# Attention's mask and tables beside the convolution buffers; first batch normalised amid the additions; leading steps project first, turn second

## The edit

The four tables and the mask move to columns 14336 and up of SCR, which no buffer of the convolution uses. SyncE loads the tables after the attention weights, ahead of most of the experts' weights, and GpSimd makes the mask ahead of `root(2)`. In `mix(1)` VectorE normalises batch 0 (`front(0, 0)`) after the sixth addition, and the eight pairs are turned into banks in the order 7, 2, 3, 4, 5, 6, 0, 1; TensorE starts on attention after five additions, not eight, ScalarE and the load of wo after one. In the step b = -1 each projection stands ahead of the turning of the head group before it, the K turning likewise behind the `rope` on VectorE, and for batch 0 alone the third projection goes to bank 2, not 3, and waits for one `rope` less.

```diff
@@ -108,6 +108,8 @@
         cnt_i = sb("cnt_i", [P, 2 * E], I32)
 
         CONSTS = 15
+
+        X_BANK = [tuple(range(8)), (7, 2, 3, 4, 5, 6, 0, 1)]
         ENDS = 2 * TMAX + 1
         PACKED = 2 * TMAX + 1 + E
 
@@ -206,11 +208,6 @@
 
 
         o = 0
-        cos_s = carve(SCR, o, HD); o += HD
-        sin_s = carve(SCR, o, HD); o += HD
-        lnw_s = carve(SCR, o, D); o += D
-        fflnw_s = carve(SCR, o, D); o += D
-        maskneg = carve(SCR, o, P); o += P
         XD = carve(SCR, o, 4, D); o += 4 * D
         Hd = carve(SCR, o, D); o += D
         hT = carve(SCR, o, 2, P); o += 2 * P
@@ -226,6 +223,14 @@
         o += 2048
         PT = [carve(SCR, o + 512 * par, 4, P) for par in range(2)]; o += 1024
         OT = carve(SCR, o, 16, P); o += 16 * P
+
+        assert o >= 14336
+        cos_s = carve(SCR, o, HD); o += HD
+        sin_s = carve(SCR, o, HD); o += HD
+        lnw_s = carve(SCR, o, D); o += D
+        fflnw_s = carve(SCR, o, D); o += D
+        maskneg = carve(SCR, o, P); o += P
+        assert o <= 16384
         mx = [carve(SCR, o + 8 * i, 2, 4) for i in range(2)]; o += 16
         nbias = [carve(SCR, o + 8 * i, 2, 4) for i in range(2)]; o += 16
         rs = [carve(SCR, o + 8 * i, 2, 4) for i in range(2)]; o += 16
@@ -354,6 +359,12 @@
         def there(b):
             return not isinstance(b, int) or 0 <= b < NB
 
+        def first_batch(p):
+            return isinstance(p, int) and p == 0
+
+        def q_bank(p, c):
+            return 2 if c in (0, 4) or first_batch(p) and c == 2 else 3
+
         def tally(offsets):
 
 
@@ -414,6 +425,10 @@
                     sp.dma_start(WK, blocks(wk)).then_inc(wr_in, 16)
                     sp.dma_start(WQ, blocks(wq)).then_inc(wr_in, 16)
                     sp.dma_start(WV, blocks(wv)).then_inc(wr_in, 16)
+                    sp.dma_start(cos_s, cos).then_inc(d_in, 16)
+                    sp.dma_start(sin_s, sin).then_inc(d_in, 16)
+                    sp.dma_start(lnw_s, lnw.partition_broadcast(P)).then_inc(d_in, 16)
+                    sp.dma_start(fflnw_s, fflnw.partition_broadcast(P)).then_inc(d_in, 16)
                 def one_expert(e):
 
                     def of(w, rows=P):
@@ -515,11 +530,7 @@
                     .then_inc(x_back[q], 16)
             mix(1)
 
-            sp.wait_ge(x_done, 16)
-            sp.dma_start(cos_s, cos).then_inc(d_in, 16)
-            sp.dma_start(sin_s, sin).then_inc(d_in, 16)
-            sp.dma_start(lnw_s, lnw.partition_broadcast(P)).then_inc(d_in, 16)
-            sp.dma_start(fflnw_s, fflnw.partition_broadcast(P)).then_inc(d_in, 16)
+            sp.wait_ge(x_done, 8 + 1)
             sp.dma_start(WO, wo.rearrange("(t p) n -> p t n", p=P)).then_inc(wo_in, 16)
             with sp.Fori(0, NB - 1) as b:
                 stream_out1(b)
@@ -699,13 +710,12 @@
             for g4 in range(4):
                 scatter(0, g4, 4, POS0[g4 % 2], HR0[g4 % 2], scattered0[g4 % 2], range(TOPK[0]))
             moe(0)
-            root(2)
-            mix(1)
-            pool.wait_ge(x_done, 16)
             g.memset(maskneg, 0.0).then_inc(consts, 1)
             pool.wait_ge(consts, CONSTS + 1)
             g.affine_select(out=maskneg, in_=maskneg, compare_op=ALU.is_ge, fill=-1e30, base=0,
                             pattern=[[-1, P]], channel_multiplier=1).then_inc(consts, 1)
+            root(2)
+            mix(1)
             root(3)
 
             def body(b):
@@ -852,7 +862,7 @@
             moe(0)
             act.wait_ge(moe_done[0], 1)
             mix(1)
-            act.wait_ge(x_done, 16)
+            act.wait_ge(x_done, 8 + 1)
 
             def body(b):
                 for i in range(4):
@@ -966,7 +976,7 @@
                 pe.wait_ge(dl_ready, 2 + 32 * (n + 1))
                 for p in range(8):
                     for q in range(4):
-                        ins = tr(PS[:, p, q * P:(q + 1) * P], dT[:, q % 2, 2 * p + q // 2, :], ident[:])
+                        ins = tr(PS[:, X_BANK[n][p], q * P:(q + 1) * P], dT[:, q % 2, 2 * p + q // 2, :], ident[:])
                     ins.then_inc(dt_full, 1)
 
             def rank(n, nb, bank, cols, full):
@@ -1128,10 +1138,12 @@
                 elif c == 4:
                     need(pe, wo_taken, p - 1)
                 else:
-                    pe.wait_ge(rope_taken, p * 5 + (c if c < 4 else 4))
+                    pe.wait_ge(rope_taken, p * 5 + (c if c < 4 else 4) - (1 if first_batch(p) and c < 4 else 0))
+                if first_batch(p) and c == 4:
+                    pe.wait_ge(rope_taken, 3)
                 w = WK if c == 0 else WV if c == 5 else WQ[:, :, (c - 1) * 512:c * 512]
                 for k in range(2):
-                    ins = mm(PS[:, 2 if c in (0, 4) else 3, :], hT[:, k, :], w[:, k, :], start=(k == 0), stop=(k == 1))
+                    ins = mm(PS[:, q_bank(p, c), :], hT[:, k, :], w[:, k, :], start=(k == 0), stop=(k == 1))
                 ins.then_inc(proj_full, 1)
 
             def q_t(b, i, p):
@@ -1209,7 +1221,7 @@
             moe(0)
             pe.wait_ge(moe_done[0], 1)
             mix(1)
-            pe.wait_ge(x_done, 16)
+            pe.wait_ge(x_done, 8 + 5)
             pe.wait_ge(wr_in, 48)
             pe.wait_ge(misc_in, 32)
 
@@ -1218,13 +1230,16 @@
                     prev = b if i else b - 1
                     coming = b + 1 if i else b
                     before = b if i > 1 else b - 1
+                    leading = isinstance(b, int) and b < 0
+                    if isinstance(b, int) and b == 0 and i == 0:
+                        pe.wait_ge(x_done, 16)
                     if there(b):
                         score(b, i)
                     if i == 0 and there(b + 1):
                         side_turn(b, 1, Hd, h_ready[1], b + 2, 2)
                     if there(before):
                         pv(b, i)
-                    if there(coming):
+                    if there(coming) and not leading:
                         q_t(b, i, coming)
                     if i == 0 and there(b + 1):
                         pe.wait_ge(side_taken, side(b, 1))
@@ -1243,6 +1258,8 @@
                         pe.wait_ge(wo_in, 16)
                     if i in (1, 2) and there(b - 1):
                         w_o(b, i - 1)
+                    if there(coming) and leading:
+                        q_t(b, i, coming)
                     if there(prev):
                         p_t(b, i)
             steps(pe, body)
@@ -1375,13 +1392,17 @@
                     if p < 8:
                         dve.wait_ge(dt_full, 8 * n + p + 1)
                         xp = X[:, 2 * p:2 * p + 2, :].rearrange("p b l -> p (b l)")
-                        v.tensor_tensor(xp, xp, PS[:, p, :], ALU.add).then_inc(x_done, 1)
+                        v.tensor_tensor(xp, xp, PS[:, X_BANK[n][p], :], ALU.add).then_inc(x_done, 1)
                     if p:
                         dve.wait_ge(x_done, 8 * n + p)
                         stats(2 * p - 2)
                         stats(2 * p - 1)
                     if p == 2:
                         ln_roots(2 * n + 1, 0, 4)
+                    if p == 5 and n:
+                        ch.link(v.memset(mcum[:, 0, :], 0.0))
+                        dve.wait_ge(d_in, 64)
+                        front(0, 0)
                 ahead()
                 ln_roots(2 * n + 1, 4, NB)
 
@@ -1589,7 +1610,7 @@
                 dve.wait_ge(proj_full, p * 6 + (n + 1 if n < 4 else 6))
 
                 need(dve, rp_ready, p * 5 + (n - 1 if n > 1 else 0))
-                bank = PS[:, 2 if n in (0, 4) else 3, :]
+                bank = PS[:, q_bank(p, n), :]
                 ps = bank.rearrange("p (h a d) -> p h a d", h=8, a=2)
                 dst = (Qr[:, (n - 1) * 512:n * 512] if n else KA).rearrange("p (h d) -> p h d", h=8)
                 bt = Bt[n % 2].rearrange("p (h a d) -> p h a d", h=8, a=2)
@@ -1656,18 +1677,16 @@
             ffn0()
             moe(0)
             mix(1, lambda: None)
-            ch.link(v.memset(mcum[:, 0, :], 0.0))
-            dve.wait_ge(d_in, 64)
             dve.wait_ge(consts, CONSTS + 2)
-            front(0, 0)
 
             def body(b):
                 for i in range(4):
                     prev = b if i else b - 1
                     coming = b + 1 if i else b
+                    leading = isinstance(b, int) and b < 0
                     if there(b):
                         masked(b, i)
-                    if there(coming):
+                    if there(coming) and not leading:
                         k_t(b, i)
                     if i == 2 and there(b - 2):
                         dve.wait_ge(side_taken, side(b, 4))
@@ -1678,6 +1697,8 @@
                         rope(b + 1, 0)
                     if there(b + 1):
                         rope(b + 1, i + 1)
+                    if there(coming) and leading:
+                        k_t(b, i)
                     if i == 1 and there(b - 2):
                         dve.wait_ge(side_taken, side(b, 3))
```

## The computation

```python
x = x + _L0_xattn_ref(_layernorm(x), L0_xattn_k, fside_S2_0, ctx_2048, ctx_2048, 8)
x = x + _L0_ffn_ref(_layernorm(x), ...)                       # 16 experts, top 2, one shared
x = x + _L1_xattn_ref(ctx_2048, ctx_2048, _layernorm(x), L1_xattn_ssm_kernel, L1_xattn_D, 8)
x = x + _L1_ffn_ref(_layernorm(x), ...)

def _L1_ffn_ref(x, ...):                                      # x: 16 batches x 128 rows x 256
    h = _rms(x, ln_w)
    q = (h @ wq).reshape(B, S, 32, 64)
    k = (h @ wk).reshape(B, S, 8, 64)
    v = (h @ wv).reshape(B, S, 8, 64)
    q, k = _rope(q, k)                                        # q*cos + rot(q)*sin
    ...
    scores = einsum(q, k) / 8                                 # causal mask, softmax, times v
    x = x + o @ wo
    ...                                                       # 16 experts, top 4
    return x + moe
```

## Baseline

| what | value |
|---|---|
| time, median of 3 runs | 1421.59 us (1420.95 to 1427.4) |
| the profiled execution: own time, span | 1426.6 us, 1425.0 us |
| mean granted TensorE clock | 0.924 of full speed |
| busy, share of the span | PE 85%, VectorE 61%, GpSimd 47%, ScalarE 36% |
| chain that ended last, by engine | PE 76%, DVE 9%, issue 5%, DMA 4%, ACT 2% |

### Profiler output for the unedited kernel

The page is one execution under the profiler, slowest core; times in us unless marked ns, Lnnn a source line. Parts: engine busy times, 40 slices in busy tenths (PEclk is TensorE's granted clock), DMA queues, the critical chain, the costliest instruction groups (busy, mean ns, idle before and its releaser), DMA issues.

```text
span 1425.0 us, 25213 instructions
## 1 busy us (share of the span) xinstructions
PE 1214.4 (85%) x5472; PEld 739.4 (52%) x5473; DVE 864.4 (61%) x3028; ACT 513.9 (36%) x1765; POOL 676.5 (47%) x551
## 2 busy tenths in 40 slices
PE   4996996999289847999999999999999639999992
PEld 2443563666144424566666665566666415555551
DVE  6988443344558847787777777777777323333332
ACT  3000220333110004655555555555556213333331
POOL 5772242455357433455545554555554314545451
PEclk9998888999779969999999999999999759999996
DMA  8346125566844120000000000000000444555557
GB/s 271 109 133 199 47 78 136 86 101 99 226 138 125 46 68 1 5 17 13 18 19 19 19 16 15 19 19 19 19 20 21 157 94 77 87 88 87 89 86 207
DMA packets 100484, 110.27 MB, mean 77 GB/s; under 512 B 9313, under 2 KB 96225, under 8 KB 100193
## 3 DMA queue, kind: packets, MB, share of 16 engines
q1 hardware_dynamic: 77792, 79.54, 18.6%
q0 software_dynamic: 21216, 28.93, 12.5%
q10 hardware_dynamic: 1440, 1.40, 0.5%
HBM read 65.69 MB, written 48.34 MB: 80 GB/s over the span
## 4 chain that ended last, share of the span: by engine, by line
PE 76%; DVE 9%; issue 5%; DMA 4%; ACT 2%; SPq 2%; POOL 1%; DVEq 0%; POOLq 0%; ACTq 0%
PE PS L1073 14%; PE PS L1134 11%; PE PS L940 8%; PE PS L1190 7%; PE PS L1109 7%; PE PS L1167 4%; PE PS L939 4%; PE PS L1157 3%; PE PS L1179 3%; PE PS L1040 3%; PE PS L1143 2%; DVE SCR L1616 2%; PE PS L1065 2%; PE PS L1082 2%; PE PS L1028 2%
## 5 line engine op out<-in xcount | busy, mean ns | idle before, releaser
L654 POOL DMA_INDIRECT stream<-SCR,row_tokens x114 | 176.9, 1552 | 207.9 <-ACT SCR L806 169.6
L1134 PE MATMUL PS<-WREG,SCR 128*128 128x512 f32 x384 | 196.2, 639 | 29.6 <-DVE X L1639 29.0
L1073 PE MATMUL PS<-WREG,SCR 128*128 x472 | 207.6, 562 | 8.9 <-issue 4.7
L819 ACT ACTIVATE SCR<-SCR 128x128 f32<-128x128 f32 x512 | 198.1, 392 | 21.2 <-DVE SCR L1620 21.0
L637 POOL DMA_INDIRECT rows_by_expert<-SCR,POS x96 | 95.1, 990 | 144.8 <-DVE POS L1426 111.2
L693 POOL TENSOR_TENSOR SCR<-SCR 128x512 f32<-128x512 f32 x128 | 136.3, 1086 | 45.2 <-DVE SCR L1630 45.2
L1549 DVE COPY SCR<-PS 128x256 f32<-128x256 f32 (+1 forms) x116 | 49.1, 423 | 177.2 <-PE PS L1082 177.2
L685 POOL TENSOR_TENSOR SCR<-SCR 128x512 f32<-128x512 f32 x64 | 81.4, 1272 | 114.2 <-DVE SCR L1601 113.9
L1616 DVE CUSTOM_DVE_ANT_0 SCR<-PS,SCR 128x128 f32<-128x128 f32 x512 | 117.6, 283 | 14.4 <-PE PS L1157 13.9
L1073 PEld LDWEIGHTS PS<-WREG,SCR 128*128 128x128 f32 x472 | 81.0, 191 | 82.2 <-issue 65.4
L1134 PEld LDWEIGHTS PS<-WREG,SCR 128*128 128x128 f32 x384 | 69.9, 202 | 94.8 <-issue 53.3
(11 more groups left out here) (185 smaller groups left out, 2158.6 us busy)
## 6 DMA issues: line engine op xcount, KB each, us to landing
SCR<-rows_by_expert SPq DMA_DIRECT2D x120, 136.5 KB, 2.1
WREG<-in_w SPq DMA_DIRECT2D x32, 256.0 KB, 3.0
WREG<-in_gu SPq DMA_DIRECT2D x16, 352.0 KB
stream<-zrow SPq DMA_DIRECT2D x2, 2176.0 KB, 12.3
WOR<-toeplitz SPq DMA_DIRECT2D x32, 128.0 KB, 2.1
X<-stream SPq DMA_DIRECT2D x8, 512.0 KB, 7.1
SCR<-stream SPq DMA_DIRECT2D x8, 512.0 KB, 8.0
WREG<-in_w SPq DMA_DIRECT2D x2, 2048.0 KB, 11.2
```

What stands on the lines that cost most here:

```text
L654: g.indirect_dma_start(out=acc[n][u][:, :], out_offset=bass.IndirectOffsetOnAxis(ap=ids[u][:], axis=0), in_=yt[u], in_offset=None, compute ...
L819: ins = a.activation(s, s, ACT.Exp, bias=nbias[i % 2][:, par, q:q + 1], scale=HD ** -0.5, accum_out=rs[i % 2][:, par, q:q + 1])
L1073: ins = mm(PS[:, 2 + u, 0:2 * inter], xTt[u][:, k, :], up[:, k, ds(e, 1), :].rearrange("p e j -> p (e j)"), start=(k == 0), stop=(k == 1))
L1134: ins = mm(PS[:, 2 if c in (0, 4) else 3, :], hT[:, k, :], w[:, k, :], start=(k == 0), stop=(k == 1))
```

## Timing with the edit

Run time went down by 0.75%.

| | before | after |
|---|---|---|
| median of 8 runs, us | 1423.29 (1420.95 to 1427.43) | 1413.62 (1406.33 to 1416.99) |
| the profiled execution: own time, span, us | 1426.6, 1425.0 | 1407.32, 1405.7 |

The ratio is 0.9925, with a 95% interval of 0.9899 to 0.995: faster by 10.7 us, between 7 and 14. Timed again beside its parts, against other runs of the kernel before, the same kernel came out at 0.9882 (0.9849 to 0.9914), 16.8 us. The ratios in this document are those of the record and not quotients of two medians (1413.62 by 1423.29 would be 0.9932, 9.7 us); each such quotient lies inside the interval that stands with its ratio.

What follows compares the result with a forecast made beforehand. The prediction took a chain of waits at the start of attention, with no engine full, as the bound; first score 12.9 us earlier and lead kept, so 1421.6 minus 13 gives 1408.5 us, range 1404 to 1414.5.

Steps and rivals of the forecast that it cites:

- the chain that was shortened: Start of attention, no engine full: late `front`, then half-speed projections waiting for `rope`, GpSimd addition and turn, first score at 544.38.
- The batch is normalised 7.9 us sooner, behind the sixth pair: Convolution's end: `front` moved behind the sixth pair has the normalised batch ready near 506.8, 7.9 us earlier.
- GpSimd's two roots of 2.27 us and two additions then hold the first turn: Leading step of attention: GpSimd's roots and 1.27 us additions put the first turn near 519.3, not 525.10, 5.8 us earlier.
- From the first turn to the first score 12.2 us: Leading step: a projection, near 3 us, and the wait around it leave the chain; first score near 531.5, 12.9 us earlier.
- From there attention runs as before: After the first score: TensorE nearly full at full clock, what follows anchored to attention's end, so the 12.9 us lead stays.
- The two steps: Start of attention: earlier `front`, 7.9 us, and third projection no longer waiting, together first score 12.9 us earlier.
- The way to the other side: First scores: clock stays at half, some 36 matmul passes at 0.8 us cost 14 us, 1423 us; slower by over 0.5%: 0.03.

## Afterwards

### Why the prediction came out as it did

**The cause.** The kernel became faster, ratio 0.9925 (0.9899 to 0.995), about 10.7 us, and 0.9882 when timed again, because in the leading step of attention TensorE now projects the next group while the last one is rotated and added, in place of waiting for it. With this new order alone the kernel took 1413.14 us, ratio 0.9919: as much as the first measurement of the whole. It shortened the way from the first turned group to the first score from 19.3 us to 8.1. In the kernel before, TensorE stands still twice on that way, until GpSimd has added the next group (the last numbers in brackets), and goes on at half clock each time:

```profile
531.86 1.11 PE L1143 MATMUL PS<-ident,SCR 128*128 128x128 f32 x4 [2.78 <-POOL SCR L685]
...
538.75 1.12 PE L1143 MATMUL PS<-ident,SCR 128*128 128x128 f32 x4 [2.88 <-POOL SCR L685]
```

With the new order one wait of 0.90 us is left of these 5.66; the third projection, 2.85 us, is done before the first turn; and the other turns and projections run at full clock, some 3.6 us less for the same work. These are the 11.2 us. The early normalising of batch 0, with the tables and the mask out of the way, gave nothing measurable alone: ratios 0.9997 and 0.9999 in two sets of 12 runs, with intervals that leave room for some 3 us either way. Both together shortened the stretch from the convolution's last turns to the first score from 49.3 us to 34.4 and 32.2 in two traces.

**Forecast and measured time.** 1408.5 us was forecast, 13 us under the kernel before; 1413.62 was measured, inside the range of 1404 to 1414.5, 9.7 us under the median beside it. The direction and the chain that was shortened stand. That the sum comes so near is partly luck: more was won ahead of the first score than forecast, and part of it was lost in attention, where nothing had been set down. Step by step:

- *The batch is normalised 7.9 us sooner, behind the sixth pair.* It was 8.3 us, from 19.6 to 11.3 after the start of the last turns. Right.
- *GpSimd's two roots of 2.27 us and two additions then hold the first turn, which comes 5.8 us sooner.* It came 6.0 us sooner, 24.1 us after the start of the last turns against 30.1, and with the roots moved behind those additions it came 3.2 us sooner still (ratio 0.9839, interval 0.981 to 0.9869, against 0.9882, 0.9849 to 0.9914, for the changed kernel timed beside it). Right, and shown as the cause. The Trainium skill (Perfetto Trace Analysis, GPSIMD Engine Instruction) advises to time GpSimd "by the start-to-start spacing of consecutive instructions"; here the two roots start at 504.54 and 506.77, 2.23 us apart, against a shown span of 2.27, so the sum holds by either.
- *From the first turn to the first score 12.2 us, where 19.3 stood.* This term was mis-sized: 10.4 and 8.1 us in the two traces of the changed kernel. Of the 7.1 us that the forecast took off, it named a projection of near 3 us and one wait. The projection left the way as forecast, but both waits for GpSimd did, 2.78 and 2.88 us, and in their place stands one of 0.63 or 0.90 for VectorE. And part of the work became faster: in the shorter trace the clock is full from before the first turn, four turns take 0.66 us in place of 1.12, and in both the last pair of projections takes 3.70 in place of 4.57. So 14.9 and 17.1 us were won to the first score, not 12.9.
- *From there attention runs as before, TensorE nearly full and at full clock, so the lead stays.* This step failed in part. TensorE was not at full clock all through attention even in the kernel before: it had nine falls to half there, 30.7 us in all. Attention, from the first score to the end of the last, took 567.4 us in the first trace of the changed kernel and 564.5 in the second, where the kernel before has 564.9 twice. It follows the granted clock: with 30.7 us at half it took 564.5 to 564.9 (the kernel before twice, the changed kernel once, and once with the later roots), with 34.1 565.8 (the new order alone), with 37.5 567.4, and with 41.0 569.4 and 569.3 (the early normalising alone). From the last turns to the end of the span 11.8 and 16.6 us were won (918.2 and 913.4 against 930.0, the mean of two), as behind attention 0.6 and 1.0 us more were lost. The ratios are worth 10.7 and 16.8 us; a trace is one execution, and that the two agree so closely may be chance.
- *The two steps were summed as if each paid for itself.* The sum was right for both together; apart it fails. The early normalising alone brought the first turn forward by 6 us, but TensorE then waited longer for GpSimd, came back at half clock and needed 20.2 and 21.0 us, not 19.3, to the first score; and attention had 41.0 us at half clock, not 30.7, and took 4.5 us more. 5.1 and 4.3 us were won to the first score, 4.5 and 4.4 given back in attention and 1.1 and 0.3 behind it: 930.6 and 930.5 us from last turns to end, against 929.9 and 930.1 in the kernel before.
- *The way to the other side was a clock that rose only by 540 to 550 us and now stays at half through the first scores, at 1423 us.* The reading under it was wrong: in the kernel before the clock rose at 521.4, and fell and rose three times more before the first score; windows show the first of these (stretch, us, busy PE, PEld, DVE, ACT, POOL, PEclk, DMA share, GB/s):

```profile
521.00:525.00 4.00, 1.32 (x3) 0.25 (x1) 1.48 (x4) 0.00 (x0) 2.48 (x2) 0.93 0.00 0
525.00:528.00 3.00, 2.90 (x8) 1.86 (x9) 0.29 (x1) 0.59 (x1) 0.05 (x1) 0.50 0.00 0
528.00:532.00 4.00, 1.22 (x4) 0.39 (x3) 1.35 (x3) 0.00 (x0) 1.26 (x1) 0.93 0.00 0
```

In the changed kernel this danger did not come: the clock was at full when scores began. More time at half clock, but in attention, is what ate the early normalising when that stood alone. The Trainium skill (TensorE: Matmul & The Clock Gate, What's actually happening) says that "the default state is throttled, and activity releases the throttle"; the trace of the changed kernel agrees for the gap: TensorE stood idle from 507.8 to 511.5, its clock fell to half just before 510, and was at full again from 517 on, after it had turned and projected since 511.5. In attention, where TensorE is busy for 34 to 35 us of each step of 36 to 37.5, the falls come as well, behind waits that are shorter still. Thirteen of the steps have one wait of 2.0 to 3.0 us each, for VectorE to add the output of an earlier batch, and each of the 79 falls in the eight traces begins around its end, from 0.8 us before it to 1.4 us after it. So in the kernel before:

```profile
676.30:678.40 2.10, 0.00 (x0) 0.00 (x0) 2.05 (x13) 2.01 (x11) 0.97 (x1) 0.99 0.36 133
678.40:681.80 3.40, 3.37 (x4) 1.40 (x5) 0.59 (x3) 1.65 (x8) 0.57 (x1) 0.50 0.12 39
```

Of the 13 such waits in a trace two to four have no fall behind them.

**What stays open.** The two traces of the changed kernel reach the last turns at 487.5 and 486.9 us, those of the kernel before at 495.1 and 499.6. The kernels with the early normalising alone or with later roots have the same instructions as the changed one up to there and reached them at 494.0, 495.1 and 497.3, and that with the new order alone, which is the kernel before up to there, at 490.9. So this is no part of the change that these runs can show; it goes with the mean granted clock of that stretch, 0.93 in the two traces of the changed kernel and 0.91 to 0.92 in the six others, and it makes the profiled spans look better than the medians. Why some of the waits in attention are followed by a fall and others not, and whether the additional falls belong to the early normalising for a reason, or to the moment at which attention then starts, was not told apart; in the first three steps they came alike in both traces. The two pieces of the new order, each turn behind the next projection and the third projection into a bank of its own without its wait for `rope`, were not timed apart. And what the early normalising adds once the order is new, 0.9882 against 0.9919 in one set of runs, has overlapping intervals.

### What to carry to other kernels

In the leading step of a software pipeline, order the work for itself: there is no other batch to fill the waits, so every independent projection belongs ahead of the turn that waits for two other engines. Before moving work earlier, find the engine that holds the next link (here 4.5 us of roots on GpSimd), or the gain turns into a wait in which TensorE loses its clock. And time each part alone: here one of the two parts was worth nothing by itself, though its own stretch was 4 to 5 us shorter.

### What the runs showed of the hardware

The granted clock of TensorE falls to half for short times even in attention, where TensorE is busy for nine tenths of each step: nine to eleven times in the 565 us, each time around the end of a wait of 2.0 to 3.0 us, of which thirteen steps have one each. Each such fall cost 1.5 us: 37.5 us a step against 36.0. Nine of them, or eleven with one of double length, are attention of 564.9 or 569.4 us at equal work. The kernel before against itself gave a ratio of 0.9993, but the time at which one and the same point is reached, 495.1 or 499.6 us, moved by 4.6 us between two traces of it, with a granted clock of 0.92 and 0.91 up to there.
